# Experts' numbers loaded one in each tile, and the gated sums of a mixture of experts formed by TensorE in PSUM

## What was changed

TensorE loads four experts' numbers ahead and then one in each tile, after the tenth of the second layer's twelve matmuls. GpSimd makes 32 diagonal matrices (16 token tiles, two gates) between gathers 3 to 7, in SBUF that is free by then. After the last tile, TensorE puts x1 into PSUM with the identity matrix, f32, two token tiles in each of the eight banks; after the fetch, it adds each result row with its diagonal matrix. VectorE takes the statistics from PSUM and ScalarE normalizes from PSUM. Fetch, layernorm and stores go in eight steps of 256 tokens in place of four of 512.

```diff
 BEHIND = 7
-LOADS = (0, 4, 12, 20, 28, 36, 44, 47)
+DUOS = TT // 2
+
+LAST_BANKS = (6, 7, 0, 1, 2, 3, 5, 4)
+DIAGONALS = {3: 8, 4: 6, 5: 6, 6: 6, 7: 6}
+FIRST_EXPERTS = 4
 F32 = mybir.dt.float32
...
         hlo = hw[:, 2048:3072].rearrange("p (r n) -> p r n", r=2)
-        yg = w1[:, 0:E // 2, :].rearrange("p e c -> p (e c)").bitcast(F32).rearrange(
-            "p (b i k n) -> p b i k n", b=B, i=QT, k=TOPK)
-        fin = w2[:, 0:E // 4, :].rearrange("p e c -> p (e c)").bitcast(F32).rearrange("p (b i n) -> p b i n", b=B, i=QT)
-        fst = hold_w[:, 0:96].rearrange("p (b i c) -> p b i c", b=B, i=QT)
-        fmv = hold_w[:, 96:128].rearrange("p (b i c) -> p b i c", b=B, i=QT)
-
-        fve, fsd, frs, fnb = [hold_w[:, 128 + 16 * n:144 + 16 * n].rearrange("p (b i) -> p b i", b=B) for n in range(4)]
+        diagonal = [v.rearrange("p (t n) -> p t n", n=P) for v in (hold_v[:, 1024:3072], hold_q[:, 2048:4096])]
+        yg = w1[:, 0:E // 2, :].rearrange("p e c -> p (e c)").bitcast(F32).rearrange("p (t k n) -> p t k n", t=TT, k=TOPK)
+        fin = w2[:, 0:E // 4, :].rearrange("p e c -> p (e c)").bitcast(F32).rearrange("p (t n) -> p t n", t=TT)
+        fst = hold_w[:, 0:96].rearrange("p (t c) -> p t c", t=TT)
+        fmv = hold_w[:, 96:128].rearrange("p (t c) -> p t c", t=TT)
+
+        fve, fsd, frs, fnb = [hold_w[:, 128 + 16 * n:144 + 16 * n] for n in range(4)]
         st = sb("st", [P, QT, 6], F32)
...
             sp.wait_ge(y_out[1], 16 * (MOE_TILES // 2))
-            for b in range(B):
-                sp.dma_start(yg[:, b, :, :, :].rearrange("p i k n -> p i (k n)"),
-                             y_scr[TOPK * b * S:TOPK * (b + 1) * S, :].rearrange("(i p k) n -> p i (k n)", p=P, k=TOPK)
-                             ).then_inc(yg_in[b], 16)
-            for b in range(B):
-                sp.wait_ge(fin_rdy, b + 1)
-                sp.dma_start(out[b * S:(b + 1) * S, :].rearrange("(i p) n -> p i n", p=P),
-                             fin[:, b, :, :]).then_inc(fin_out, 16)
-            sp.wait_ge(fin_out, 16 * B)
+            for d in range(DUOS):
+                sp.dma_start(yg[:, 2 * d:2 * d + 2, :, :].rearrange("p i k n -> p i (k n)"),
+                             y_scr[TOPK * 2 * P * d:TOPK * 2 * P * (d + 1), :].rearrange("(i p k) n -> p i (k n)", p=P, k=TOPK)
+                             ).then_inc(yg_in[d], 16)
+            for d in range(DUOS):
+                sp.wait_ge(fin_rdy, d + 1)
+                sp.dma_start(out[2 * P * d:2 * P * (d + 1), :].rearrange("(i p) n -> p i n", p=P),
+                             fin[:, 2 * d:2 * d + 2, :]).then_inc(fin_out, 16)
+            sp.wait_ge(fin_out, 16 * DUOS)
         @block.gpsimd
...
                                         ysb[:, j % 2, :], None).then_inc(y_out[j % 2], 16)
+            made_diagonals = 0
             for j in range(MOE_TILES):
                 gather(j)
+                for n in range(made_diagonals, made_diagonals + DIAGONALS.get(j, 0)):
+                    t, c = n // TOPK, n % TOPK
+                    if n == 0:
+                        pool.wait_ge(gate_step, 3)
+                    pool.tensor_tensor(diagonal[c][:, t, :], ident[:, :], gate[:, t, c:c + 1].to_broadcast([P, P]),
+                                       ALU.mult).then_inc(diag_rdy, 1)
+                made_diagonals += DIAGONALS.get(j, 0)
                 if j >= BEHIND:
                     scatter(j - BEHIND)
             for j in range(MOE_TILES - BEHIND, MOE_TILES):
                 scatter(j)
-
-
-            for b in range(1, B):
-                pool.wait_ge(f_scaled, b)
-                pool.tensor_tensor(yg[:, b, :, 0, :], yg[:, b, :, 0, :], x1[:, QT * b:QT * (b + 1), :],
-                                   ALU.add).then_inc(f_sum, 1)
         @block.scalar
...
             result(MOE_TILES - 1, 0, True)
-            def scale_first(b):
-                act.wait_ge(yg_in[b], 16)
-                for i in range(QT):
-                    ins = act.activation(yg[:, b, i, 0, :], yg[:, b, i, 0, :], ACT.Copy, scale=gate[:, QT * b + i, 0:1])
-                ins.then_inc(f_scaled, 1)
-
-
             act.sqrt(warm[:, :], ones_f[:, 0:1]).then_inc(fwarm, 1)
-            for b in range(1, 3):
-                scale_first(b)
-            def deviation(b):
-                act.wait_ge(fvar, b + 1)
-                act.sqrt(fsd[:, b, :], fve[:, b, :]).then_inc(fstd, 1)
+
+            def deviation(d):
+                act.wait_ge(fvar, d + 1)
+                act.sqrt(fsd[:, 2 * d:2 * d + 2], fve[:, 2 * d:2 * d + 2]).then_inc(fstd, 1)
             deviation(0)
-            scale_first(3)
-            for b in range(B):
-                if b + 1 < B:
-                    deviation(b + 1)
-                act.wait_ge(fnb_rdy, b + 1)
-                for i in range(QT):
-                    ins = act.activation(fin[:, b, i, :], fin[:, b, i, :], ACT.Identity, scale=frs[:, b, i:i + 1],
-                                         bias=fnb[:, b, i:i + 1])
+            for d in range(DUOS):
+                if d + 1 < DUOS:
+                    deviation(d + 1)
+                act.wait_ge(fnb_rdy, d + 1)
+                for i in range(2):
+                    t = 2 * d + i
+                    ins = act.activation(fin[:, t, :], ps[:, LAST_BANKS[d], i * H:(i + 1) * H], ACT.Identity,
+                                         scale=frs[:, t:t + 1], bias=fnb[:, t:t + 1])
                 ins.then_inc(fin_rdy, 1)
...
             hidden(MOE_TILES - 1, 0)
-            def scale_and_shift(b):
-                dve.wait_ge(fstd, b + 1)
-                dve.reciprocal(frs[:, b, :], fsd[:, b, :]).then_inc(f_rec, 1)
-                dve.wait_ge(f_rec, b + 1)
-                dve.scalar_tensor_tensor(fnb[:, b, :], fmv[:, b, :, 0], -1.0, frs[:, b, :],
-                                         ALU.mult, ALU.mult).then_inc(fnb_rdy, 1)
-
-            for b in range(B):
-                f = fin[:, b, :, :]
-                s0 = 3 * QT * b
-                if b == 0:
-                    dve.wait_ge(yg_in[b], 16)
-                    for i in range(QT):
-                        dve.scalar_tensor_tensor(yg[:, b, i, 0, :], yg[:, b, i, 0, :], gate[:, i, 0:1], x1[:, i, :],
-                                                 ALU.mult, ALU.add).then_inc(f_first, 1)
-                    dve.wait_ge(f_first, QT)
-                else:
-                    dve.wait_ge(f_sum, b)
-                for i in range(QT):
-                    dve.scalar_tensor_tensor(f[:, i, :], yg[:, b, i, 1, :], gate[:, QT * b + i, 1:2], yg[:, b, i, 0, :],
-                                             ALU.mult, ALU.add).then_inc(f_step, 1)
-                for i in range(QT):
-                    dve.wait_ge(f_step, s0 + i + 1)
-                    dve.bn_stats(fst[:, b, i, :], f[:, i, :]).then_inc(f_step, 1)
-                for i in range(QT):
-                    dve.wait_ge(f_step, s0 + QT + i + 1)
-                    dve.bn_aggr(fmv[:, b, i, :], fst[:, b, i, :]).then_inc(f_step, 1)
-                dve.wait_ge(f_step, s0 + 3 * QT)
-                dve.tensor_scalar(fve[:, b, :], fmv[:, b, :, 1], EPS, None, ALU.add).then_inc(fvar, 1)
-                if b > 0:
-                    scale_and_shift(b - 1)
-            scale_and_shift(B - 1)
+            def scale_and_shift(d):
+                s = slice(2 * d, 2 * d + 2)
+                dve.wait_ge(fstd, d + 1)
+                dve.reciprocal(frs[:, s], fsd[:, s]).then_inc(f_rec, 1)
+                dve.wait_ge(f_rec, d + 1)
+                dve.scalar_tensor_tensor(fnb[:, s], fmv[:, s, 0], -1.0, frs[:, s], ALU.mult, ALU.mult).then_inc(fnb_rdy, 1)
+
+            for d in range(DUOS):
+                dve.wait_ge(f_sum, d + 1)
+                for i in range(2):
+                    dve.bn_stats(fst[:, 2 * d + i, :], ps[:, LAST_BANKS[d], i * H:(i + 1) * H]).then_inc(f_step, 1)
+                for i in range(2):
+                    dve.wait_ge(f_step, 4 * d + i + 1)
+                    dve.bn_aggr(fmv[:, 2 * d + i, :], fst[:, 2 * d + i, :]).then_inc(f_step, 1)
+                dve.wait_ge(f_step, 4 * d + 4)
+                dve.tensor_scalar(fve[:, 2 * d:2 * d + 2], fmv[:, 2 * d:2 * d + 2, 1], EPS, None, ALU.add).then_inc(fvar, 1)
+                if d > 0:
+                    scale_and_shift(d - 1)
+            scale_and_shift(DUOS - 1)
         @block.tensor
...
             e = []
-            def experts():
-                n, upto = len(e), LOADS[LOADS.index(len(e)) + 1]
-                pe.load(number[n:upto], ei[0:1, n + 2:upto + 2])
-                e.extend(pe.snap(reg, min_val=0, max_val=E - 1) for reg in number[n:upto])
+            def experts(count):
+                n = len(e)
+                pe.load(number[n:n + count], ei[0:1, n + 2:n + count + 2])
+                e.extend(pe.snap(reg, min_val=0, max_val=E - 1) for reg in number[n:n + count])
             pe.wait_ge(ei_rdy, 1)
-            experts()
+            experts(FIRST_EXPERTS)
```

(30 more changed lines are left out.)

## What the kernel has to compute

```python
x = layernorm(x + attention(x))            # x: 4 x 512 x 256 f32, 16 heads, causal
x = layernorm(x + moe(x))
def moe(x):                                # T = 2048 tokens, 16 experts, 2 for each token
    logits = x @ router_w
    top_vals, top_ids = top_k(logits, 2)
    probs = softmax(top_vals)
    combine[t, top_ids] += probs           # 16 columns for each token
    for e in range(16):
        out += combine[:, e:e + 1] * (silu(x @ W1[e]) @ W2[e])   # W1[e] 256 x 512, W2[e] 512 x 256
    return out
```

## The kernel as it stood

| what | value |
|---|---|
| time, median of 3 runs | 460.68 us (459.82 to 461.5) |
| the profiled execution's own time | 461.12 us |
| its span | 458.2 us |
| PE busy | 367.4 us (80%) |
| DVE busy | 247.3 us (54%) |
| ACT busy | 228.2 us (50%) |
| POOL busy | 228.3 us (50%) |

### Profiler output for the unedited kernel

How to read it: one execution, slowest core, us unless ns; L and a number is a source line. 1 busy time by engine, 2 the same in 40 slices (tenths; PEclk the granted TensorE clock), 3 DMA queues, 4 the chain that set the end, 5 groups by cost and what they waited for, 6 DMA issues and landing times.

```text
span 458.2 us, 9920 instructions
## 1 busy us (share of the span) xinstructions
PE 367.4 (80%) x3627; PEld 263.0 (57%) x3627; DVE 247.3 (54%) x541; ACT 228.2 (50%) x395; POOL 228.3 (50%) x285
## 2 busy tenths in 40 slices
PE   1997889999999999978886339998989898996000
PEld 0564344454545454535776229898989898995000
DVE  3542946677877787721696663333333333331593
ACT  5443046787777777783777132332333233333245
POOL 3000035757676667672467335665656565643140
PEclk9999558999999999999995557999999999999555
DMA  8989603655546535226256102232222232321905
GB/s 275 321 279 272 188 6 94 167 141 156 140 118 186 159 96 151 86 92 182 92 186 183 47 25 79 83 90 84 94 82 93 82 94 74 93 74 51 353 20 177
DMA packets 46530, 60.33 MB, mean 132 GB/s; under 512 B 5082, under 2 KB 36058, under 8 KB 46490
## 3 DMA queue, kind: packets, MB, share of 16 engines
q1 hardware_dynamic: 41978, 47.44, 34.3%
q0 software_dynamic: 4512, 12.33, 8.9%
HBM read 40.78 MB, written 18.74 MB: 130 GB/s over the span
## 4 chain that ended last, share of the span: by engine, by line
PE 66%; DVE 16%; DMA 7%; ACT 4%; issue 3%; SPq 1%; POOL 1%; ACTq 0%
PE ps L1126 14%; PE ps L1139 13%; PE ps L983 9%; PE ps L948 8%; PE ps L969 8%; PE ps L904 5%; DVE m L694 5%; PE ps L951 3%; PE ps L1114 2%; DVE w L883 2%; PE ps L992 2%; DMA hold_q<-maskb 1%; DMA w<-y_scr 1%; DMA x_scr<-hold_q 1%; PE ps L1081 1%
## 5 line engine op out<-in xcount | busy, mean ns | idle before, releaser
L694 DVE TENSOR_REDUCE m<-ps 128x1 f32<-128x512 f32 (+3 forms) x176 | 102.8, 634 | 42.2 <-PE ps L951 42.1
L557 ACT ACTIVATE w<-ps 128x1024 f32<-128x1024 f32 (+1 forms) x64 | 58.4, 915 | 34.9 <-PE ps L969 34.9
L446 POOL TENSOR_SCALAR_AFFINE_SELECT w<-w 128x256 f32<-128x256 f32 x64 | 26.0, 406 | 99.4 <-ACT w L557 99.3
L1139 PE MATMUL ps<-w,wqkv 128*128 x564 | 69.3, 273 | 6.6 <-issue 6.5
L1126 PE MATMUL ps<-hold_q,w 128*128 128x128 bf16 x1128 | 72.9, 223 | 0.0
L849 DVE TENSOR_TENSOR wqkv<-wqkv 128x512 bf16<-128x512 f32 x47 | 32.6, 694 | 74.3 <-ACT wqkv L618 74.3
L488 POOL DMA_INDIRECT hold_v<-x_scr,gidx x47 | 45.6, 971 | 50.1 <-PE ps L1114 34.7
L948 PE MATMUL ps<-w,hold_q 66*128 66x512 bf16 (+3 forms) x256 | 65.1, 324 | 6.4 <-DMA hold_q<-maskb 2.9
L1126 PEld LDWEIGHTS ps<-hold_q,w 128*128 x1128 | 67.2, 100 | 0.0
L1139 PEld LDWEIGHTS ps<-w,wqkv 128*128 128x128 bf16 x564 | 52.9, 98 | 13.3 <-issue 7.4
L618 ACT ACTIVATE wqkv<-ps 128x512 f32<-128x512 f32 x47 | 28.1, 597 | 62.7 <-PE ps L1126 62.7
(11 more groups left out here) (133 smaller groups left out, 474.7 us busy)
## 6 DMA issues: line engine op xcount, KB each, us to landing
hold_w<-W_dram SPq DMA_DIRECT2D x32, 512.0 KB, 4.8
q_scr<-w SPq DMA_DIRECT2D x16, 256.0 KB, 2.6
k_scr<-w SPq DMA_DIRECT2D x16, 256.0 KB, 3.2
hold_q<-q_scr SPq DMA_DIRECT2D x16, 256.0 KB, 3.7
w<-k_scr SPq DMA_DIRECT2D x16, 256.0 KB, 4.5
w<-y_scr SPq DMA_DIRECT2D x4, 1024.0 KB, 9.0
ax<-xT_dram SPq DMA_DIRECT2D x4, 512.0 KB, 7.5
x_scr<-hold_q SPq DMA_DIRECT2D x4, 512.0 KB, 4.2
```

The costliest lines, as they stand in the source:

```text
L557: act.activation(dst, src, ACT.Exp, scale=1.0 / HD ** 0.5).then_inc(exp_done, 1)
L694: dve.tensor_reduce(m8[:, g % 2, heads[0]:heads[-1] + 1, i], bank, X, ALU.max).then_inc(bank_free, 1)
L1139: ins = pe.matmul(ps[:, 4 + k, 0:H], h[:, k, c * P:(c + 1) * P], blocks[c, r], start=(n == 0), stop=(n == len(terms) - 1))
```

## Forecast, written ahead of the run

The prediction took TensorE to bound the tiles and VectorE's chain the 35.3 us after the last scatter. It took 6 us off for hidden loads and 11 at the end: 460.7 - 6 - 11 = 443.7 us, between 438.5 and 450.

## Timing with the edit

The edit saved 2.4% of the run time.

The kernel after the change takes 448.77 us, median of 4 runs (448.02 to 451.26), against 460.25 us before (459.64 to 461.5) on the same chip: a ratio of 0.9757 (95% interval 0.972 to 0.9794), 11.5 us less. The forecast was 443.7 us. The profiled execution is the longest of the four, 451.26 us with a span of 449.5, and it came to the first tile's turn of tokens 2.0 us later than the kernel before (275.43 against 273.40); so its stretches are compared by their lengths, not by where they start.

A forecast was written before the change was run, and what follows sets the result against it.

The forecast's parts named there:

- the other two steps: Loads hidden in the tiles, 6 us off, and the stretch after the last scatter, 11 us off.
- The loads, one in each tile, hidden: In the tiles: TensorE's queued work hides one number loaded per tile; 6 us come off.
- GpSimd's diagonals fall where gathers run tiles ahead: In GpSimd's program: making the diagonals falls where gathers are tiles ahead; no cost entered in the sum.
- The end, 11 us shorter: From last scatter to end, 35.3 us before: products move to TensorE, end near 446.5 or 448 us, 11 us off.
- sixteen f32 matmuls in 3.70 us: TensorE's price at the end: sixteen f32 matmuls 3.70 us at full clock, so a step of four 0.92 us.
- VectorE at 1.5 us a step: At the end: VectorE's statistics and small operations, about 1.5 us a step; eight steps from 428 end near 441.
- the fetch's 1.33 us: At the end: the fetch brings a step in about 1.33 us, the last at about 437.
- half clock, 1.85 us a step: At the end: a TensorE step of four matmuls takes 1.85 us at half clock; kernel's end then 448.
- The slower way, a fixed price of each load that nothing hides: Second layer's matmuls: 43 loads at 1.3 us less 6.5, with the tail's gain, about 499 us; chance of slower 0.05.

## Review

### Why the prediction was right in its direction and too low by 5 us

The forecast was 443.7 us with a range of 438.5 to 450; the kernel took 448.77, against 460.25 before. The main cause of the gain is the end, where the gated sums moved from VectorE, ScalarE and GpSimd to TensorE and go in eight steps in place of four: from the last scatter to the end of the span it went from 35.3 to 24.2 us. The main cause of what is missing is the place of the 32 diagonal matrices in GpSimd's program: they delay the first scatters, and that takes back 8.2 us, more than the single loads save in the tiles. The forecast had no term for this. That the time still lies within its range, 1.2 us below the upper end, is luck: the other two steps together were worth 18.5 us where 17 had been forecast, which without the wait gives 441.8 us, and nothing in the forecast set the range for such a wait.

- **The loads, one in each tile, hidden: right, and undersized.** 6 us were forecast to come off. TensorE's five stops of 1.3 us vanish and the tiles run at 2.87 us each. The full price of a load of eight was 1.47 us of a tile's time, so 7.4 us came off; with the loads changed alone the kernel took 451.47 us against 459.94, and its tiles 132.2 us against 139.6. The price does go with the count: ahead of the second layer a load of eight cost 1.47 us and one of three 0.09 (2.96 us from 408.46 to 411.42 against 2.87), which is 0.28 us for each number between three and eight. The place helps too: after the tenth matmul of the second layer a load of eight cost 0.99 us, and the kernel with such loads, and with the diagonals spread as told below, took 446.94 us against 441.55 with single ones. The Trainium skill, "Runtime: NRT & Kernel Launch", section "Instruction fetch mechanics", puts register loads from memory at about 200 ns each; the loads here are from SBUF, and the 0.28 us are of the same order.
- **"GpSimd's diagonals fall where gathers run tiles ahead", and so were given no cost: this step failed.** It was true of the gathers; no gather came late for TensorE. But in the same program the scatter of tile 0 stands behind gather 7, and so behind all 32 diagonals. At 0.36 us a diagonal and 0.99 a gather, a round of one gather and six diagonals takes GpSimd about 3.3 to 3.8 us, more than a tile's 2.87. The first scatter began 11.2 us after its row was copied, ScalarE waited 9.0 us for one of two result buffers, TensorE 5.54, and the tile behind that wait ran at half clock for 2.65 us more. With the diagonals made one in each of tiles 8 to 39 and nothing else changed, the wait is gone, the tiles take 132.4 us in place of 140.4 and the kernel 441.55 us. With the loads in groups of eight as before, but the diagonals and sums of the change, the wait is still there (5.0 us) and the kernel takes 455.62.
- **The end, 11 us shorter: right in size, by errors that cancelled.** Sixteen records of the attention's output projection were read as sixteen f32 matmuls in 3.70 us; they are eight, as each f32 matmul leaves two records. So a step of four matmuls takes 1.73 us at full clock, not 0.92, and putting x1 into PSUM takes 7.07 us, not 3.7. VectorE at 1.5 us a step, the bound that was forecast, is not it: TensorE is. Leaving out the second gate's matmuls took the kernel with spread diagonals from 441.55 to 440.07 us, 2.9 us by ratios, and most steps then came at the fetch's 1.33 us, which had been forecast rightly. Counted from the landing of the last scatter, the forecast had the steps begin after 5.1 us, take 13 and leave 5.5 to the end, 23.6 us; measured were 3.8, 14.4 and 6.0, 24.2 us. So the steps began earlier than forecast and took longer. The forecast also allowed for half clock, 1.85 us a step, but the profile grants 1.00 from 420 to 444 us, where x1's matmuls bridge the fetch. That 1.85 is close to 1.73 is chance. How much of the 11.1 us the sums on TensorE bring and how much the finer steps is not settled: with four steps of 512 tokens and spread diagonals the kernel took 447.91 us, and the end of that profiled execution was 30.9 us long against 24.0 with eight.
- **The slower way, a fixed price of each load that nothing hides:** it did not come about; a tile with one load takes 2.87 us, as one without.

The sum that is measured: 11.1 off at the end, 7.4 off for the loads, 8.2 on for the wait and its half clock, 0.6 off in the first tiles (6.22 us in place of 6.82 from the first turn to the first second layer; no run tells why), together 10.9; the medians are 11.5 apart. The spans of the two profiled executions are only 8.7 apart, as the one after began its tiles 2.0 us later, which no run explains either.

### What to carry to other kernels

When work is put into an engine's gaps, look at every stream that this engine serves: the operation furthest back in its program, here the first scatter behind seven gathers, feels the whole of it, and a ring of two buffers hands the delay on to TensorE. Spread such work as one piece in each turn, where each turn has room for it. And check how many records a matmul leaves before its price is read from a count in the profile.

### What was not expected of the hardware

A load of registers on TensorE is not one price: eight numbers cost 1.47 us ahead of a second layer, eight cost 0.99 us in its middle, and one costs nothing that the tile's 2.87 us show.

A wait of 5.54 us cost TensorE another 2.65 us behind it, since it came back at a granted clock of 0.50. With the end in four steps, a wait of 2.0 us before the sums was followed by a granted clock of 0.57 from 423 to 427 us and by matmuls at half pace (15.75 us for 64 records against 14.07), while with eight steps, where x1's matmuls run up to the first sum, the clock stayed at 1.00.

GpSimd's and VectorE's operations take longer where they meet. From the timeline of the kernel after:

```profile
282.42 0.39 POOL L510 TENSOR_TENSOR hold_q<-ident,gate 128x128 f32<-128x128 f32 x1
282.48 0.92 DVE L847 TENSOR_TENSOR wqkv<-wqkv 128x512 bf16<-128x512 f32 x1 [0.98 <-ACT wqkv L624]
282.77 0.88 POOL L510 TENSOR_TENSOR hold_v<-ident,gate 128x128 f32<-128x128 f32 x1
```

The second of these diagonals takes 0.88 us in place of 0.39 and VectorE's subtraction 0.92 in place of 0.69; the first diagonal overlaps it too and is no longer than usual. The Trainium skill, "GPSIMD Engine Reference", section "1. Specifications", states that GpSimd's way to SBUF is shared with VectorE when the latter has two inputs in SBUF; VectorE's subtraction is such an operation, and the trace agrees with 0.92 us in place of 0.69.
